# Local attention with the probabilities scaled by ScalarE, and first batches normalised in the stage before

### What does this kernel compute?

```python
def _L0_attn_b_ref(x, wq, wk, wv, wo):          # HEAD_DIM 128, 32 query heads, 8 key heads, window 128
    q = _rope((x @ wq).reshape(B, S, 32, 128), pos)
    k = _rope((x @ wk).reshape(B, S, 8, 128), pos)
    v = (x @ wv).reshape(B, S, 8, 128)
    scores = jnp.einsum('bqhgd,bshd->bhgqs', qg, k) * sm_scale
    scores = jnp.where(allowed[None, None, None], scores, neg)   # j <= i and j > i - 128
    attn = jax.nn.softmax(scores, axis=-1)
    return jnp.einsum('bhgqs,bshd->bqhgd', attn, v).reshape(B, S, 4096) @ wo
...
x = x + attn_a(layernorm(x))     # causal, 32 heads of 16, one key head, ALiBi
x = x + ffn(layernorm(x))        # routed: one row of each block of 32 is kept, INTER 1792
x = x + attn_b(layernorm(x))     # above
x = x + ffn(layernorm(x))        # the same weights again
```

### Which lines change?

In the window stage, VectorE only inverts the sums and does so before the key's rotation; ScalarE scales each of the four parts by its inverse and counts each, and TensorE starts the transposes with the first two parts.

```diff
             def turn(it, u):
 
-                e.wait_ge(p_ready, it * UNITS + u + 1)
-                e.wait_ge(pt_low, it * UNITS + u)
+                wait(e, pt_low, it * UNITS + u)
                 for k in range(ST):
+                    if k == 0:
+                        e.wait_ge(p_ready, (it * UNITS + u) * ST + 2)
+                    elif k + 1 < ST:
+                        e.wait_ge(p_ready, (it * UNITS + u) * ST + k + 2)
                     mm = e.transpose(pt[:, 2 * k * P:(2 * k + 1) * P], probs[:, u % 2, k, P:2 * P], ident[:, :])
                     if k + 1 < ST:
                         e.transpose(pt[:, (2 * k + 1) * P:(2 * k + 2) * P], probs[:, u % 2, k + 1, 0:P], ident[:, :])
...
-            def normalise(it, n, chain):
+            def invert_total(it, n):
                 e.wait_ge(exp_done, (it * UNITS + n + 1) * ST)
-                chain(e.reciprocal(share[:, n % 2], total[:, n % 2]))
-                for t in range(ST):
-                    part = probs[:, n % 2, t, (P if t == 0 else 0):]
-                    last = e.tensor_scalar(part, part, share[:, n % 2, t:t + 1], None, ALU.mult)
-                last.then_inc(p_ready, 1)
+                e.reciprocal(share[:, n % 2], total[:, n % 2]).then_inc(share_ready, 1)
...
                         find_min(it, u + 1)
                     if not (first and u < GRP):
                         add_out(pair, it, u)
+                    if more:
+                        invert_total(it, u + 1)
                     for kind, n in steps[1:]:
                         if kind == "K":
                             rope(it, kind, n)
-                    if more:
-                        normalise(it, u + 1, chain)
                     low_out(it, u)
...
                                  accum_out=total[:, n % 2, t:t + 1]).then_inc(exp_done, 1)
+                e.wait_ge(share_ready, it * UNITS + n + 1)
+                for t in range(ST):
+                    part = probs[:, n % 2, t, (P if t == 0 else 0):]
+                    e.activation(part, part, ACT.Copy, scale=share[:, n % 2, t:t + 1]).then_inc(p_ready, 1)
```

```diff
-            ahead = 2 if kind in ("mean", "var") else 1
-            return (kind, b + ahead, i) if b + ahead < NB else None
+            if kind in ("mean", "var"):
+                return (kind, b + 2, i) if b + 2 <= NB else None
+            return (kind, b + 1, i) if b + 1 < NB else None
...
-                    if b + 2 < NB and p == 32:
+                    if b + 2 <= NB and p == 32:
                         inverse_std(b + 2, chain)
...
-        BEFORE = ["mean", "var", "T"]
+        BEFORE = ["T"] if given else ["mean", "var", "T"]
...
-                    if c == 2 and not last:
+                    if c == 2 and (ahead or not last):
                         centre(it)
...
+            if given:
+                e.sem_inc(zl_ready, DT)
+                e.sem_inc(z_ready, 1)
+                e.sem_inc(dve_step, 3)
+            else:
+                first_centre()
+                variance(None)
+                first_normalise(Chain(e, dve_step))
+                low_z(None)
```

```diff
-                for k in range(2):
-                    e.wait_ge(ring_free[k], pair * KVH * (len(proj) // 2))
-                e.wait_ge(s_max, pair * (KVH * UNITS * ST))
-                layernorm_sums(pair)
-                e.wait_ge(ln_yl, pair * 2 * DT + DT)
+                it = pair * KVH - 1
+                if pair == 0:
+                    mean(0, 1)
+                else:
+                    for k in range(2):
+                        e.wait_ge(ring_free[k], pair * KVH * (len(proj) // 2))
+                    e.wait_ge(s_max, pair * (KVH * UNITS * ST))
+                    for half in range(2):
+                        mean(pair, half)
+                    for half in range(2):
+                        var(pair, half)
+                    e.wait_ge(ln_yl, (ln(pair, 0) + 1) * DT)
                 for kind, n in FIRST:
-                    project(pair * KVH - 1, kind, n)
-                e.wait_ge(ln_yl, pair * 2 * DT + 2 * DT)
-                e.wait_ge(ln_vare, pair * 2 + 2)
-                score(pair * KVH - 1, UNITS)
+                    if pair == 0 and kind == "N":
+                        var(0, 1)
+                    project(it, kind, n)
+                e.wait_ge(ln_vare, ln(pair, 1) + 1)
+                if pair:
+                    e.wait_ge(ln_yl, (ln(pair, 1) + 1) * DT)
+                score(it, UNITS)
...
+                    if pair == 0 and first and u == 2:
+                        e.wait_ge(ln_yl, (ln(0, 1) + 1) * DT)
...
             def before(pair):
-                for half in range(2):
-                    centre(pair, half)
-                for half in range(2):
-                    normalise_rows(pair, half, Chain(e, dve_step, pair * (6 + KVH * UNITS) + 3 * half))
+                chain = Chain(e, dve_step, step(pair))
                 it = pair * KVH - 1
+                if pair == 0:
+                    centre(0, 1)
+                else:
+                    for half in range(2):
+                        centre(pair, half)
+                    for half in range(2):
+                        variance(pair, half)
+                        normalise_rows(pair, half, chain)
                 e.wait_ge(tables_in, 48)
                 for kind, n in FIRST:
                     if kind in "QK":
                         rope(it, kind, n)
                     if kind == "N":
+                        if pair == 0:
+                            variance(0, 1)
                         low_values(it, n)
                 find_min(it, UNITS)
-                normalise(it, UNITS, Chain(e, dve_step, pair * (6 + KVH * UNITS) + 6))
+                invert_total(it, UNITS)
+                if pair == 0:
+                    normalise_rows(0, 1, chain)
...
-            with e.Fori(0, NB // 2) as pair:
+            for pair in range(NB // 2):
                 before(pair)
                 body(pair, 0, pair * KVH, True, False)
...
+                    load_kv(0, it)
+                    load_q(0, it, 0)
+                    for to, table in zip((cos, sin, mask), tables):
+                        e.dma_start(to[:, :], table).then_inc(tables_in, 16)
+                    load_q(0, it, 1)
...
+        z = [sb(f"z_{x}", [P, DT, S], F32R) for x in ("high", "low")]
         ffn_w = [ins[f"L0_ffn_{n}"] for n in ("c1_w", "c2_w", "w1", "w2t")]
         with nc.cleanup_on_exit():
             causal_attention(nc, [ins[f"L0_attn_a_{n}"] for n in ("Wqkv", "Wo")], ins["L0_attn_a_hidden_states"],
-                             [ins[n] for n in ("eye", "ones", "masks", "q_rows", "k_rows")], xt, consts)
+                             [ins[n] for n in ("eye", "ones", "masks", "q_rows", "k_rows")], xt, consts, z)
         with nc.cleanup_on_exit():
-            ffn(nc, "f1_", ffn_w, xt, consts, rank=ins["rank"])
+            ffn(nc, "f1_", ffn_w, xt, consts, z, rank=ins["rank"], ahead=True)
         with nc.cleanup_on_exit():
             window_attention(nc, [ins[f"L0_attn_b_{n}"] for n in ("wq", "wk", "wv", "wo")], xt, consts,
-                             [ins[n] for n in ("cos", "sin", "window")])
+                             [ins[n] for n in ("cos", "sin", "window")], z)
         with nc.cleanup_on_exit():
-            ffn(nc, "f2_", ffn_w, xt, consts, out=out)
+            ffn(nc, "f2_", ffn_w, xt, consts, z, out=out, given=False)
```

More of the change, by code:

```diff
@@ L77, in ffn @@
         c2s = sb(f"{tag}c2_stacked", [CROWS, INTER], F32R)
-        zh, zl = (sb(f"{tag}z_{x}", [P, DT, S], F32R) for x in ("high", "low"))
+        zh, zl = z
         zf = sb(f"{tag}z", [P, DT, S])
@@ L306, in body @@
                         down(it, 2 * c - 1)
-                    if c == 1 and not last:
+                    if c == 1 and (ahead or not last):
                         mean(it)
-                    if c == 4 and not last:
+                    if c == 4 and (ahead or not last):
                         var(it)
@@ L406, in body @@
                 for c in range(NCH):
-                    if c == 2 and not last:
+                    if c == 2 and (ahead or not last):
                         centre(it)
-                    if c == 5 and not last:
+                    if c == 5 and (ahead or not last):
                         variance(it)
@@ L414, in body @@
                             find_max(it, c + 1, half, chain)
-                    if c == 5 and not last:
+                    if c == 5 and (ahead or not last):
                         normalise(it, chain)
+                if ahead or not last:
+                    low_z(it)
                 if not last:
-                    low_z(it)
                     stack_t(it)
@@ L489, in body @@
                         high_w2(c + 1)
-                    if last:
+                    if last and not ahead:
                         continue
@@ L499, in body @@
                         seed(it)
+                if ahead or not last:
```

(67 more changed lines are left out.)

151 lines of the change are left out of this document (85 added, 66 removed).

### What does the profiler show before the change?

One profiled execution on the slowest core, in us unless ns is written; L12 is line 12 of the kernel. 1 busy time (PEld: TensorE's weight loads), 2 busy tenths in 40 slices (PEclk: granted clock), 3 DMA queues, 4 the chain that ended last, 5 costly groups with the idle time before them and its releaser, 6 DMA issues. The chain is left out here.

```text
span 2945.4 us, 42286 instructions
## 1 busy us (share of the span) xinstructions
PE 2643.6 (90%) x14500; PEld 2055.6 (70%) x14500; DVE 2000.7 (68%) x4010; ACT 1119.9 (38%) x2440; POOL 985.7 (33%) x726
## 2 busy tenths in 40 slices
PE   5788888588999889999999987999999999699899
PEld 3444444366777578888888866888888887477677
DVE  3665653277777577777777747777777776677775
ACT  2354545232221344444444434444444443232221
POOL 2112101263221254444443423444443442452221
PEclk7899899799999999999999998999999999899999
DMA  5334232400000110111010100111001100300000
GB/s 170 87 92 127 79 88 60 130 1 1 1 0 1 52 37 8 36 36 36 28 34 8 36 30 8 37 36 36 28 7 36 36 22 1 112 1 15 14 14 15
DMA packets 114432, 117.53 MB, mean 40 GB/s; under 512 B 7204, under 2 KB 86948, under 8 KB 114276
## 3 DMA queue, kind: packets, MB, share of 16 engines
q1 hardware_dynamic: 113968, 115.77, 13.0%
q10 hardware_dynamic: 340, 0.14, 0.0%
HBM read 92.09 MB, written 22.68 MB: 39 GB/s over the span
## 5 line engine op out<-in xcount | busy, mean ns | idle before, releaser
L1857 POOL TENSOR_TENSOR rope_straight<-rope_straight,rope_crossed 128x512 f32<-128x512 f32 x160 | 206.9, 1293 | 583.1 <-DVE rope_crossed L1665 583.1
L539 POOL TENSOR_TENSOR f_hidden_low<-f_hidden,f_hidden_high 128x512 fp32r<-128x512 f32 x112 | 144.9, 1294 | 527.2 <-ACT f_hidden_high L485 527.2
L954 DVE TENSOR_REDUCE a_max<-a_work 128x1 f32<-128x384 f32 (+3 forms) x352 | 204.9, 635 | 106.8 <-PE a_work L845 103.7
L1762 ACT ACTIVATE probs<-probs,exp_bias 128x256 f32<-128x256 f32 (+1 forms) x512 | 240.3, 471 | 6.6 <-DVE exp_bias L1644 6.6
L1069 ACT ACTIVATE a_probs<-a_scores 128x512 f32<-128x512 f32 x320 | 173.9, 597 | 158.3 <-PE a_scores L867 81.2
L1823 ACT CAST probs_turned_high<-probs_turned 128x896 fp32r<-128x896 f32 x128 | 116.3, 908 | 298.8 <-PE probs_turned L1548 298.8
L1652 DVE TENSOR_SCALAR probs<-probs,exp_sum_inverse 128x256 f32<-128x256 f32 (+1 forms) x512 | 224.6, 499 | 4.6
L1663 DVE SCALAR_TENSOR_TENSOR rope_straight<-proj,cos_table 128x512 f32<-128x512 f32 x160 | 110.1, 688 | 161.7 <-PE proj L1506 161.0
L1506 PE MATMUL w_sum<-o_high,wo_high 128*128 128x512 f32 x512 | 203.5, 397 | 7.6 <-DVE xt L1690 4.7
L1506 PE MATMUL proj<-y_high,wq_high 128*128 128x512 f32 x512 | 209.6, 409 | 0.5 <-DVE rope_crossed L1665 0.5
L1506 PE MATMUL w_sum<-o_high,wo_low 128*128 128x512 f32 x512 | 202.6, 396 | 0.0
(11 more groups left out here) (244 smaller groups left out, 7269.3 us busy)
## 6 DMA issues: line engine op xcount, KB each, us to landing
a_queries<-a_q_stacked SPq DMA_DIRECT2D x16, 1024.0 KB, 6.5
wq_raw<-in_L_attn_b_wq SPq DMA_DIRECT2D x32, 512.0 KB, 3.8
wo_raw<-in_L_attn_b_wo SPq DMA_DIRECT2D x16, 1024.0 KB, 6.9
a_q_stacked<-a_q_part_high SPq DMA_DIRECT2D x32, 256.0 KB
f_w_raw<-in_L_ffn_w SPq DMA_DIRECT2D x14, 512.0 KB, 10.3
f_w_raw<-in_L_ffn_w2t SPq DMA_DIRECT2D x14, 512.0 KB, 11.1
a_q_stacked<-a_q_part_low SPq DMA_DIRECT2D x16, 256.0 KB
wkv_raw<-in_L_attn_b_wk SPq DMA_DIRECT2D x16, 256.0 KB, 6.6
```

The source lines that it names most:

```text
L539: e.tensor_tensor(hl[:, j % 2], hm[:, :], f32(hh[:, j % 2]), ALU.subtract).then_inc(hl_ready, 1)
L954: e.tensor_reduce(mx[:, t % 2, to:to + nh], bank, AX.X, ALU.max).then_inc(work_free[k], 1)
L1762: e.activation(part, part, ACT.Exp, bias=bias[:, n % 2, t:t + 1], scale=-1.0, accum_out=total[:, n % 2, t:t + 1]).then_inc(exp_done, 1)
L1857: e.tensor_tensor(ra[:, slot], ra[:, slot], rb[:, slot], ALU.add).then_inc(roped, 1)
```

### What were the times without the change?

| what | before |
|---|---|
| median of 3 runs | 2951.88 us (2949.28 to 2951.93) |
| profiled execution, its own time | 2947.21 us |
| its span in the trace | 2945.4 us |
| TensorE busy | 2643.6 us, 90% |
| VectorE busy | 2000.7 us, 68% |
| ScalarE busy | 1119.9 us, 38% |
| GpSimd busy | 985.7 us, 33% |
| mean granted TensorE clock | 0.948 |

### Faster or slower?

Faster: a run takes 2.3% less time than it did.

| | before | after |
|---|---|---|
| median | 2950.58 us (2948.82 to 2951.93) | 2883.49 us (2880.12 to 2885.92) |
| ratio to before | 1 | 0.9772 (0.9755 to 0.9789) |
| span in the trace | 2945.4 us | 2881.4 us |
| TensorE / VectorE / ScalarE / GpSimd busy, us | 2643.6 / 2000.7 / 1119.9 / 985.7 | 2615.5 / 1775.2 / 1311.4 / 1006.8 |

The change takes 67 us off, 2.3%.

What follows compares the result with a forecast made beforehand. The prediction took TensorE as the bound in the window attention, its waits there being nearly all for scaled probabilities. Terms: 2952 - 35 - 11 - 10 + 5 = 2901 us; predicted 2900 us, range 2877 to 2924.

Steps and rivals of the forecast that it cites:

- The wait in the window stage: Window attention: TensorE's wait for scaled probabilities goes away, 42 to 61 us over two pairs, counted as 35 us gained.
- The reason given for that wait: Window attention: the 24 waits are units where VectorE rotates a key first; inverting before rotation and scaling on ScalarE removes them.
- ScalarE has room: Window attention: ScalarE, 38% busy overall, takes 512 scalings at 471 ns, about 240 us; nothing counted for it.
- The way to a slower kernel: Window attention: ScalarE's scaling delays casts TensorE waits for, 0.5 us in each of 128 units, about 2965 us; slower 0.05.
- The starts: First FFN and window stage starts: without the layer norm there, TensorE begins earlier, counted as 11 and 10 us gained.
- The price of normalising earlier: Causal attention's third round and first FFN's last batch: normalisation done there, where other engines are busier, costs about 5 us.

### Why was the prediction right?

The kernel became 67 us faster, 2950.58 to 2883.49 us, ratio 0.9772 (0.9755 to 0.9789); forecast were 2900 us and a range of 2877 to 2924. The main cause is that TensorE no longer waits for the scaled probabilities in the window stage: that wait stood 20.9 us before the transposes in one of two pairs and 1.4 us in 2 places afterwards. With the scaling change alone the kernel took 2903.16 us, 51 us less than before. And the main cause of that wait was that VectorE's scaling was held while GpSimd split the next weights: with only those splits shrunk to one column, and the work in them left out, the kernel of before took 2911.17 us, 40 us less. The total was forecast well; the reason behind its largest term was mostly wrong, and that it did no harm is partly luck. Term by term:

- **The wait in the window stage, counted at 35 us, was worth 51.** The forecast took the wait itself, 42 to 61 us over two pairs, and took off a part for stalls that would come back behind other releasers. Inside the pair none did: TensorE was busy 598.57 of 600 us afterwards, up from 583.91. The waits also cost clock, which the forecast left out: over those 600 us the granted clock rose from 0.99 to 1.00, some 6 us in one pair as an estimate from these two figures. This is the term that was most mis-sized in us.
- **The reason given for that wait was mostly wrong.** The forecast put all 24 places of it down to the units in which VectorE rotates a key before it scales, and held the inverse ahead of the rotation for the cure. With VectorE scaling ahead of the rotation the kernel gained only 5 us (2949.41 us); with ScalarE scaling and the inverse left behind the rotation it gained 48 us (2906.63 us). The longest waits stand in other units: two scalings of 0.345 us each took 3.82 us beside GpSimd's splits of 2.40 and 1.32 us. With the splits shrunk and VectorE scaling ahead of the rotation the kernel took 2904.82 us, as fast as with ScalarE within the uncertainty, so the load of VectorE as such is no cause. The short waits, in the units with a rotation, are the second and smaller part. There too a scaling was held, 1.21 instead of 0.285 us, beside GpSimd's addition in the rotation; whether the rotation itself adds anything was not tried. That the early scaling gained so little also has to do with the clock: the waits left in a pair fell from 20.9 to 15.7 us, but the granted clock fell with them, from 0.99 to 0.98 over 600 us of the first pair and from 0.98 to 0.96 in the second. The sum came out near since it was taken from the wait itself, whatever made it, and since the change moved the engine and not only the order.
- **That ScalarE has room** held: a scaling costs it 472 ns, as forecast from the exp's 471 ns, 205.2 us in all, and TensorE waits for it 1.4 us in a pair. The way to a slower kernel, casts that come later, did not appear.
- **The starts, counted at 11 and 10 us**, gave 14.4 and 12.2 us. In the first FFN the stretch from the end of the attention to the first turned mask fell from 57.6 to 43.2 us, in the window stage the one to the first addition from 97.6 to 85.4 us, as means over the traces with and without the change.
- **The price of normalising earlier, counted at 5 us, was 12.3 us**: 8.1 in the causal attention and 4.2 in the first FFN's last batch, by the same means. Net the two norms give 14 us by the traces; undoing both cost 0.37% or 11 us in the timed runs. The forecast for both together was 16.
- **The unrolled loop over pairs was left out of the sum**, and gives 8 us (alone, with the weights loaded ahead of the tables: 2944.85 us, ratio 0.9973, 0.9958 to 0.9988). Behind the branch back to the second pair TensorE stood 7 to 8 us at issue, with no release shown that it waited for. The trace of before has this gap too, 7.05 us ahead of the second pair's first sum at 1757.42, and the forecast had not looked there.

The terms as measured, 51 + 14 + 8, sum to 73 us against 67 measured; each carries an uncertainty of several us. The forecast of 2900 us was 17 us too high: 16 us too little was counted for the scaling and 8 us left out for the loop, against 2 us too much for the two norms and the 6 us by which the change gave less than its parts add up to. What stays open: how the 40 us divide among GpSimd's three kinds of splits (output, key and value, and query weights), since all were shrunk at once; whether the short waits need the rotation at all; and what makes the branch back between the pairs cost 7 to 8 us.

### What carries over to other kernels?

When a short instruction has a small median and a maximum several times as large, look at what the other engines ran in those places before explaining a wait behind it by the order of the program; moving the instruction to an engine that is not held can be worth more than moving it forward. Count the places of a wait against the reason that you give for it: 24 places do not fit 15 units. Compare the granted clock too, since here a wait cost more than the time that TensorE stood idle. Work that is hidden in a stage before still has a price there, so measure both ends, and over several traces: the same attention code ended anywhere from 545.6 to 552.3 us in nine traces. Look in the trace for a gap at issue where a long outer loop branches back, and unroll it if one is there; of three loops here only one had it.

### What did the runs show of the hardware?

- A VectorE scaling of 128x256 (0.345 us in the median) took up to 2.56 us while GpSimd split weights in SBUF: 2.55 us beside a split of 2.40 us, and the one behind it 1.35 us beside a split of 1.32 us. One of 128x128 took 1.21 instead of 0.285 us beside an addition of 1.29 us. The same scalings on ScalarE never took over 0.498 us in the first pair.
- The branch back of the loop over the two pairs left TensorE idle for 7.05 us at issue in the kernel before and 7.85 us in another run, and for none when unrolled. The branches of the FFN's loop cost at most 1.5 us, with waits of about 5.4 us between batches either way, and across those of the loop over key heads TensorE was busy 600.00 of 600 us.
- The granted clock from 1100 to 1700 us was 0.99 with the waits, 0.98 with the early scaling on VectorE, whose long waits were left, and 1.00 with the scaling on ScalarE.
